# Routed experts over fixed DRAM regions: 39 tiles instead of 46, rows scattered back by their own number

## The chip, the cores and the metric

The kernel runs on one core of one Trainium2 chip, in one launch. The metric is the device time in microseconds; the kernel before takes 876.07 us (median of 3 runs, 875.59 to 878.25). Its engines are named as in the profile: PE multiplies matrices, DVE and ACT work on vectors, POOL also issues the indirect DMAs, SP issues most other DMAs.

## The reference

The input x has 4 sequences of 1024 tokens of 128 values. First `x = x + attention(layernorm(x))` with 16 heads of 8 values. Then `x = x + ffn(layernorm(x))`, a mixture of 8 experts with one expert per token and a shared expert:

```
scores = x @ router                       # 4096 x 8
gate   = sigmoid(score of the best expert)
h      = silu((gate*x) @ w1[e]) * ((gate*x) @ w3[e])      # 352 wide
routed = h @ w2[e]
out    = silu(x @ ws1) * (x @ ws3) @ ws2 + routed
```

Every token counts in exactly one expert. All of it is float32; how many tokens an expert gets is known only at run time.

## The kernel before

Tokens are worked on in 32 tiles of 128. Attention goes through 256 steps (16 groups of 16: four batch rows times four groups of heads); in its steps DVE takes the row maxima of the scores (`row_max`, line 1269), ACT the exponentials, PE scores and values. SP moves the next group's operands (`load_group`), the numerators and denominators of each half (`move_half`), and at the start of rows 1 to 3 it collects the heads of the row before (`gather_heads`, whose `den` load is waited for by DVE's `invert`). After each group of the first two rows, SP clears a share of the DRAM buffer x_sorted with zeros (`clear_rows`, line 474).

The experts come in two phases. When three quarters of the tokens (24 tiles) have left attention, near its end, they are counted per expert (`count_tokens` on PE), `expert_rows(0)` rounds each expert's count up to whole tiles of 128 rows, `token_rows(0)` gives each token its row in x_sorted, `tile_table(0)` gives each tile its expert, and POOL scatters the 24 tiles of gated tokens (line 672). The last 8 tiles follow behind attention in the same way, with rows of their own. Rounding up costs up to 7 tiles more than tokens fill in each phase: 24 + 7 = 31 slots early, 8 + 7 = 15 late, NT = 46.

Behind attention stands a stream of 78 tiles: 24 shared (the shared expert on a tile of tokens), 31 routed, 15 routed, 8 shared. All engines go through it in one order, written out by hand, by iterations u. For a routed slot j, in the iteration before its own:

- SP has loaded its 128 rows into `xs_sb` (`load_sorted`, line 535, a ring of two: load j waits for the transpose of slot j - 2).
- PE transposes them (`turn_x`, line 1117), ACT copies the result (line 850), DVE copies the expert's w1 and w3 (`copy_weights`, line 1462).

In iteration u PE does the six matmuls of the hidden layer (`hidden_routed` line 1148, `hidden_shared` line 1135; both wait until DVE's `gate_hidden` of tile u - 2 has read its buffer), ACT does silu (line 855), DVE the product (`gate_hidden`, line 1449). In iteration u + 2, as the last thing, PE does the output matmuls (`outputs`, line 1158); ACT copies y (`keep_y`, line 861) and SP stores it to y_sorted (`store_y`, line 540, issued five slots behind the loads). For a shared tile DVE adds y to x (line 1466).

Within an iteration PE's order is: transpose of the next slot, hidden layer of tile u, outputs of tile u - 2. So the outputs of slot j end in the iteration that began with the transpose of slot j + 3:

```
turn_x(STREAM[u + 1][1])
hidden_routed(u, i)
outputs(u - 2, *STREAM[u - 2])
```

The routed rows come back through POOL: once all 31 early slots are stored, it gathers the 24 early tiles by token (line 710), then, once all 46 are, the 8 late ones. `add_routed(k)` on DVE (line 1472) adds four tiles at a time to x; the first six parts stand in the iterations from `FINAL_FROM` (u of the first late shared tile, plus one), the last two at the end; SP stores them (line 553).

The iterations u = 20 to 25 also hold the late routing: choice, gates, counts, places (`PLACE_LAST` = 23) and table (`TABLE_LAST` = 25), mostly small steps of DVE one behind the other. POOL's program has, in order, the 24 early scatters, the normalising of the last tiles, the 8 late scatters, the gathers.

Of the kernel before, what the change touches and what calls it, by code (L numbers as in the profile page):

```python
# [6 lines left out]
F32 = mybir.dt.float32  # L7
# [5 lines left out]
P = 128  # L13
# [38 lines left out]
SLOTS = tuple(len(tiles) + E - 1 for tiles in PHASES)  # L52
FIRST_SLOT = 0, SLOTS[0]
NT = sum(SLOTS)

# [30 lines left out]
LAG = 5  # L86


def preln_attention_moe_kernel(nc, x_in, w_q, w_k, w_v, w_o, router, w1, w3, w2, ws1, ws3, ws2, out):
# [13 lines left out]
    x_sorted = nc.dram_tensor("x_sorted", (NT * P, D), F32, kind="Internal").ap()  # L103
    y_sorted = nc.dram_tensor("y_sorted", (NT * P, D), F32, kind="Internal").ap()

    with ExitStack() as ctx:
# [11 lines left out]
        attn = sb("attn", [P, T, D], F32)  # L118
        xnT = attn[:].rearrange("p t d -> p (t d)")
# [35 lines left out]
        gated = attn  # L155
# [9 lines left out]
        xs_sb = piece(2 * P, P)  # L165
        y_sb = piece(4 * P, P)
        silu_sb = piece(6 * P, FC * P)
        w13_copy = q_aug[:].rearrange("p a h s -> p (a h s)").bitcast(F32)[:, 0:2 * 2 * F].rearrange(
            "p (r n) -> p r n", r=2)
        gT_sb = piece(6 * P + 2 * FC * P + 2 * F, FC * P, 3)  # L170
        zeros = sb("zeros", [P, P], F32)
# [12 lines left out]
        place = sb("place", [P, n_early * E], F32)  # L184
        n_tiles = sb("n_tiles", [P, E], F32)
        last_tile = sb("last_tile", [P, E], F32)
        first_row = sb("first_row", [P, E], F32)
        tile_cmp = sb("tile_cmp", [1, SLOTS[0], E], F32)
        tile_sum = sb("tile_sum", [1, SLOTS[0]], F32)
        tile_expert = sb("tile_expert", [1, NT], mybir.dt.int32)  # L190
        row_f = sb("row_f", [P, T], F32)
# [90 lines left out]
        zero_rows = sem("zero_rows")  # L282
        stats2_done = sem("stats2_done")
# [21 lines left out]
        xs_loaded = [sem(f"xs_loaded{i}") for i in range(2)]  # L305
# [10 lines left out]
        y_stored = [sem(f"y_stored{i}") for i in range(2)]  # L316
# [86 lines left out]
        def _(sp):  # L403
# [64 lines left out]
            x_blocks = x_sorted.rearrange("(j p) d -> p j d", p=P)  # L468
# [34 lines left out]
            def batch_row(b, last):  # L503
                for g in range(NG):
# [17 lines left out]
                    if b < 2:  # L522
                        clear_rows(b * NG + g)
# [19 lines left out]
            for arrived, first, n, tiles in zip(scattered, FIRST_SLOT, SLOTS, PHASES):  # L543
                sp.wait_ge(arrived, 16 * len(tiles))
                for j in range(first, first + n):
                    load_sorted(j)
                    if j >= LAG:
                        store_y(j - LAG)
            for j in range(NT - LAG, NT):
                store_y(j)  # L550
# [6 lines left out]
        def _(pool):  # L557
# [57 lines left out]
            pool.wait_ge(w2_clear, 1)  # L615

# [58 lines left out]
            for n in range(ALL_STEPS):  # L675
# [12 lines left out]
                if n == SCATTER_AT:  # L688
# [6 lines left out]
                    for t in PHASES[0]:  # L695
                        scatter(t)
# [832 lines left out]
```

## Time and profile before

| | us |
|---|---|
| timed runs, median of 3 | 876.07 |
| the profiled execution | 882.81 |
| its span (first to last instruction) | 880.9 |
| PE busy in the span | 839.1 |
| DVE busy | 724.8 |
| ACT busy | 681.9 |
| POOL busy | 184.1 |

The profiled execution is a single one and somewhat longer than the timed ones. Times within it are counted from the span's start. A row of the timeline has start, duration, engine, line, operation, what it writes and reads, the count of merged instructions, and in brackets how long the engine was idle before and what released it. Matmul of float32 shows up as two rows of the instruction count for each one in the code.

### The profile page before, as it was taken

How to read it: one execution, taken by the hardware profiler on the slowest of the kernel's cores; microseconds unless marked ns; L12 is line 12 of the kernel's file. 1: busy time of each engine (PE TensorE's matmuls, PEld its weight loads, DVE VectorE, ACT ScalarE, POOL GpSimd, SP SyncE). 2: the span in 40 equal slices, each digit the busy share in tenths (PEclk: the TensorE clock that was granted, in tenths of full speed). 3: DMA queues.
4: the chain of work that ended last, by engine and by line, in shares of the span. 5: the costliest groups of instructions: out<-in, count | busy, mean ns of one | idle time of the engine just before them, and what ended most of it. 6: DMA issues, size and time to landing. Idle time of an engine off the chain costs nothing.

```text
span 880.9 us, 20759 instructions
## 1 busy us (share of the span) xinstructions
PE 839.1 (95%) x8034; PEld 365.6 (42%) x8034; DVE 724.8 (82%) x935; ACT 681.9 (77%) x1339; POOL 184.1 (21%) x360
## 2 busy tenths in 40 slices
PE   6899999999999999999999999999999989999997
PEld 4433222222223322222332222233223389999997
DVE  6997799999999999999999999999993044655545
ACT  3584799999997899999889999988999922444442
POOL 5264000000003100000410000041006604300175
PEclk9996799999999999999999999999999999999999
DMA  5653911302132030313202020300000120122235
GB/s 149 120 157 89 248 42 26 60 5 60 40 81 58 6 60 4 60 35 81 40 6 42 5 42 21 81 8 5 6 5 29 55 63 1 38 74 61 71 102 147
DMA packets 60401, 50.27 MB, mean 57 GB/s; under 512 B 11952, under 2 KB 49936, under 8 KB 60304
## 3 DMA queue, kind: packets, MB, share of 16 engines
q1 hardware_dynamic: 58088, 44.55, 21.3%
q0 software_dynamic: 2048, 4.20, 1.7%
q8 instruction: 65, 1.06, 0.5%
q14 instruction: 32, 0.26, 0.1%
q10 hardware_dynamic: 168, 0.20, 0.1%
HBM read 29.38 MB, written 19.14 MB: 55 GB/s over the span
## 4 chain that ended last, share of the span: by engine, by line
PE 46%; DVE 29%; issue 12%; POOL 6%; ACT 5%; DMA 1%; SPq 1%; POOLq 0%; DVEq 0%
DVE neg_max L1269 24%; PE ps L1023 15%; PE ps L968 13%; PE ps L1148 5%; POOL k_aug L710 3%; PE ps L1158 3%; ACT probs L797 3%; PE ps L954 3%; PE ps L1135 2%; PE ps L901 2%; POOL v_aug L595 1%; ACT o_rows L841 1%; PE ps L1051 1%; PE ps L906 1%; DVE stats L1197 1%
## 5 line engine op out<-in xcount | busy, mean ns | idle before, releaser
L1269 DVE TENSOR_REDUCE neg_max<-ps 128x1 f32<-128x1024 f32 x512 | 587.2, 1214 | 22.2 <-PE ps L954 21.3
L797 ACT ACTIVATE probs<-ps 128x512 f32<-128x512 f32 x1024 | 554.3, 598 | 41.7 <-PE ps L968 28.8
L1023 PE MATMUL ps<-probs,v_aug 128*32 128x256 f32 x4096 | 327.8, 392 | 12.3 <-ACT o_rows L841 5.9
L954 PE MATMUL ps<-k_aug,q_aug 48*128 48x512 bf16 x1024 | 310.2, 386 | 4.5 <-DVE neg_max L1269 3.0
L968 PE MATMUL ps<-q_aug,k_aug 51*128 51x512 bf16 x1024 | 307.8, 384 | 1.4 <-DVE max_parts L1291 1.0
L1023 PEld LDWEIGHTS ps<-probs,v_aug 128*32 128x32 f32 x4096 | 81.1, 108 | 221.9 <-issue 119.1
L968 PEld LDWEIGHTS ps<-q_aug,k_aug 51*128 51x128 bf16 x1024 | 61.0, 93 | 207.1 <-ACT probs L797 175.3
L1449 DVE TENSOR_TENSOR probs<-probs,ps 128x384 f32<-128x384 f32 x78 | 43.1, 554 | 101.6 <-ACT probs L855 37.8
L855 ACT ACTIVATE probs<-ps 128x384 f32<-128x384 f32 x78 | 38.1, 490 | 55.0 <-PE ps L1135 37.4
L1148 PE MATMUL ps<-probs,q_aug 128*128 128x128 f32 x552 | 69.3, 275 | 1.4 <-DVE q_aug L1462 1.3
L954 PEld LDWEIGHTS ps<-k_aug,q_aug 48*128 48x128 bf16 x1024 | 57.6, 94 | 26.5 <-DVE neg_max L1269 20.8
L622 POOL CAST max_split<-neg_max 128x32 bf16<-128x32 f32 x15 | 3.1, 209 | 308.2 <-DVE neg_max L1269 308.2
L1148 PEld LDWEIGHTS ps<-probs,q_aug 128*128 128x128 f32 x552 | 65.3, 192 | 1.8 <-ACT probs L850 1.5
L1158 PE MATMUL ps<-xn,probs 128*128 (+1 forms) x468 | 64.7, 275 | 0.0
L1158 PEld LDWEIGHTS ps<-xn,probs 128*128 128x128 f32 x468 | 58.4, 192 | 0.0
L1135 PE MATMUL ps<-x2nT,w 128*128 128x128 f32 x384 | 48.4, 276 | 0.3 <-DVE probs L1449 0.3
L710 POOL DMA_INDIRECT k_aug<-y_sorted,row x32 | 32.9, 1029 | 69.9 <-DMA y_sorted<-probs 60.5
L1135 PEld LDWEIGHTS ps<-x2nT,w 128*128 128x128 f32 x384 | 45.4, 192 | 0.9 <-issue 0.9
L861 ACT ACTIVATE probs<-ps 128x128 f32<-128x128 f32 x46 | 12.7, 277 | 39.1 <-PE ps L1158 38.2
L595 POOL COPY v_aug<-v_tok 128x64 f32<-128x64 f32 x64 | 12.1, 235 | 112.3 <-PE ps L1023 103.4
L672 POOL DMA_INDIRECT x_sorted<-attn,row x32 | 31.5, 983 | 15.6 <-issue 9.2
L1462 DVE COPY q_aug<-w 128x704 f32 x46 | 24.6, 534 | 11.0 <-issue 10.4
(125 smaller groups left out, 435.4 us busy)
## 6 DMA issues: line engine op xcount, KB each, us to landing
q_parts<-probs SPq DMA_DIRECT2D x24, 128.0 KB, 2.4
k_parts<-probs SPq DMA_DIRECT2D x24, 128.0 KB, 2.4
probs<-x_sorted SPq DMA_DIRECT2D x46, 64.0 KB
y_sorted<-probs SPq DMA_DIRECT2D x46, 64.0 KB
q_aug<-q_parts SPq DMA_DIRECT2D x30, 96.0 KB
k_aug<-k_parts SPq DMA_DIRECT2D x30, 96.0 KB
w<-L_ffn_w_eDF SPq DMA_DIRECT2D x2, 1408.0 KB, 8.1
x_sorted<-zeros SPq DMA_DIRECT2D x7, 384.0 KB, 2.8
```

The costliest lines, as they stand in the source:

```text
L672: pool.indirect_dma_start(out=x_sorted, out_offset=bass.IndirectOffsetOnAxis(ap=row[:, t:t + 1], axis=0), in_=gated[:, t, :], in_offset=No ...
L710: pool.indirect_dma_start(out=gathered[:, t, :], out_offset=None, in_=y_sorted[0:slots * P, :], in_offset=bass.IndirectOffsetOnAxis(ap=row ...
L797: act.activation(probs[:, n % 2, head_at(n, p), :], ps[:, ring_bank("scores", n, p), :], ACT.Exp).then_inc(exp_done, 1)
L855: act.activation(silu_sb[:, u % 2, :], ps[:, u % 2, 0:FC * P], ACT.Silu).then_inc(silu_done, 1)
L954: mm = pe.matmul(ps[:, tr_bank(w) + half, :], q_aug[rows, g % NG, pair, t * P:(t + 1) * P], k_aug[rows, g % NG, pair, half * CH:(half + 1) ...
L968: pe.matmul(ps[:, ring_bank("scores", n, place), :], k_aug[rows, g % NG, pair, t * P:(t + 1) * P], q_aug[rows, g % NG, pair, half * CH:(ha ...
L1023: mm = pe.matmul(ps[32 * j:32 * j + 32, ACC, queries], v_aug[:, g % 2, t, j, :], probs[:, n % 2, j, queries], start=(t == 0 and part == 0) ...
L1135: mm = pe.matmul(ps[:, 2 * k + p, c * P:(c + 1) * P], w13[:, f:f + P], x2nT[:, t * P:(t + 1) * P], start=True, stop=True)
L1148: mm = pe.matmul(ps[:, 2 * k + p, c * P:(c + 1) * P], w13_copy[:, j % 2, f:f + P], xT_sb[:, j % 2, :], start=True, stop=True)
L1158: mm = pe.matmul(ps[:, 6 + u % 2, 0:D], gT_sb[:, u % 3, c * P:(c + 1) * P], w2_sb[:, c * D:][:, bass.ds(col, D)], start=(c == 0), stop=(c ...
L1269: dve.tensor_reduce(neg_max[:, w // UNITS % 2, u:u + 1], ps[:, tr_bank(w):tr_bank(w) + 2, :], mybir.AxisListType.XY, ALU.max, negate=True) ...
L1449: dve.tensor_tensor(gT_sb[:, u % 3, :], silu_sb[:, u % 2, :], ps[:, 2 + u % 2, 0:FC * P], ALU.mult).then_inc(h_read, 1)
```

## The change

The sorted buffer becomes `x_region`: each expert has a fixed region of 4096 rows, and rows are 129 values long: the 128 of the token and, as an integer, its number. A token's row is now the expert's base plus its rank among all tokens of that expert, in both phases, so late tokens go on where the early ones ended. A tile is either full or open: of the early tokens at least 17 tiles are always full, whatever the counts, and these are the early slots; the 22 late slots take all the rest. NT = 39, and the stream is 24 shared, 17 routed, 22 routed, 8 shared.

The rows of a slot begin at a place known only at run time, `tile_base`, which SP reads into a register for each load. The 129th value of each row leaves the load with it, and POOL scatters the slot's y directly to the tokens' rows of a new DRAM tensor `routed`; numbers of 4096 or more (rows never filled) are out of bounds and skipped. Token numbers stay in the ring `xs_sb` until that scatter is done; both rings now have six places. The gathers of POOL become eight plain loads of SP, issued when all scatters have landed. The clearing writes all 263 blocks of the regions in 13 DMAs, with a number out of bounds in the 129th place. `expert_rows` goes; the table gets more steps.

```diff
+FULL_TILES = -(-(len(PHASES[0]) * P - E * (P - 1)) // P)
+NT = T + E - 1
+SLOTS = FULL_TILES, NT - FULL_TILES
+REGION = T * P
+REGIONS = E * REGION + (E - 1) * P
+Y_RING = 6
+CLEARS = 13
+CLEAR = -(-(REGIONS // P) // CLEARS)
...
             def clear_rows(k):
-                n = -(-NT // (2 * NG))
-                blocks = slice(k * n, min((k + 1) * n, NT))
-                sp.dma_start(x_blocks[:, blocks, :], zeros[:].rearrange("p (o d) -> p o d", o=1).broadcast_to(
-                    [P, blocks.stop - blocks.start, D])).then_inc(zero_rows, 16)
+                blocks = slice(k * CLEAR, min((k + 1) * CLEAR, REGIONS // P))
+                sp.dma_start(x_blocks[:, blocks, :], blank[:].rearrange("p (o d) -> p o d", o=1).broadcast_to(
+                    [P, blocks.stop - blocks.start, D + 1])).then_inc(zero_rows, 16)
...
-                    if b < 2:
+                    if at == 0:
+                        sp.wait_ge(consts, CONSTS)
+                    if b * NG + g < CLEARS:
                         clear_rows(b * NG + g)
...
-            def load_sorted(j):
-                if j >= 2:
-                    sp.wait_ge(xsT_psum, j - 1)
-                sp.dma_start(xs_sb[:, j % 2, :], x_sorted[j * P:(j + 1) * P, :]).then_inc(xs_loaded[j % 2], 16)
-            def store_y(j):
-                sp.wait_ge(y_copied, j + 1)
-                sp.dma_start(y_sorted[j * P:(j + 1) * P, :], y_sb[:, j % 2, :]).then_inc(y_stored[j % 2], 16)
+            def load_slot(j):
+                if j in FIRST_SLOT:
+                    phase = FIRST_SLOT.index(j)
+                    sp.wait_ge(scattered[phase], 16 * len(PHASES[phase]))
+                    sp.wait_ge(table_ready, phase + 1)
+                base = sp.value_load(tile_base[0:1, j:j + 1], min_val=0, max_val=REGIONS - P)
+                if j >= Y_RING:
+                    sp.wait_ge(y_stored[j % Y_RING], 16 * (j // Y_RING))
+                sp.dma_start(xs_sb[:, j % Y_RING, :], x_region[bass.ds(base, P), :]).then_inc(xs_loaded[j % Y_RING], 16)
...
+            for j in range(NT):
+                load_slot(j)
+            for r in range(Y_RING):
+                sp.wait_ge(y_stored[r], 16 * len(range(r, NT, Y_RING)))
+            routed_tiles = routed[0:T * P, :].rearrange("(t p) d -> p t d", p=P)
+            for k, tiles in enumerate(FINAL_PARTS):
+                sp.dma_start(gathered[:, tiles, :], routed_tiles[:, tiles, :]).then_inc(gathered_in[k], 16)
...
+            made(pool.iota(first_row[:], [[REGION, E]], base=0, channel_multiplier=0,
+                           allow_small_or_imprecise_dtypes=True))
+            made(pool.iota(blank[:, D:D + 1].bitcast(mybir.dt.int32), [[1, 1]], base=T * P, channel_multiplier=1))
+            made(pool.memset(used[:], 0.0))
...
+            pool.wait_ge(qk_psum, 2 * NCH)
+            pool.wait_ge(v_psum, NCH)
+            pool.iota(row_ids[:, :, D:D + 1].rearrange("p t o -> p (t o)").bitcast(mybir.dt.int32), [[P, T]], base=0,
+                      channel_multiplier=1).then_inc(ids_made, 1)
...
-                    pool.wait_ge(zero_rows, 16 * 2 * NG)
                     pool.wait_ge(rows_ready, 1)
+                    pool.wait_ge(ids_made, 1)
...
-            for tiles, slots in zip(PHASES, (SLOTS[0], NT)):
-                pool.wait_ge(y_stored[0], 16 * ((slots + 1) // 2))
-                pool.wait_ge(y_stored[1], 16 * (slots // 2))
-                for t in tiles:
-                    gather(t, slots)
+            for j in range(NT):
+                pool.wait_ge(y_copied, j + 1)
+                pool.indirect_dma_start(out=routed, out_offset=bass.IndirectOffsetOnAxis(
+                    ap=slot_ids[:, j % Y_RING, :], axis=0), in_=y_sb[:, j % Y_RING, :], in_offset=None,
+                    bounds_check=T * P - 1, oob_is_err=False
+                    ).then_inc(y_stored[j % Y_RING], 16)
...
                     if n == PLACE_AT:
-                        expert_rows(0)
                         token_rows(0)
                     if n == TABLE_AT:
-                        tile_table(0)
+                        full_tiles()
+                        tiles_used()
...
-                dve.wait_ge(gathered_in[k], 16 * (tiles.stop - tiles.start))
+                dve.wait_ge(gathered_in[k], 16)
...
                 if u == PLACE_LAST:
-                    expert_rows(1)
                     token_rows(1)
                 if u == TABLE_LAST:
-                    tile_table(1)
+                    open_tiles()
```

`full_tiles` and `open_tiles` find, from the counts, the expert and the first row of each slot in 10 and 14 steps of DVE (`tile_table` had 3), `tiles_used` takes 5 more between the two. `expert_rows` had 5.

## Rows read from the trace of the kernel before

**Rows 1.** The page's first line.
```profile
span 880.9 us, 20759 instructions
```
**Rows 2.** Windows: stretch, its length, busy us of each engine, granted clock, DMA share.
```profile
767.00:854.00 87.00, 86.97 (x780) 86.83 (x779) 44.79 (x84) 38.35 (x123) 20.76 (x21) 1.00 0.28 77
```
**Rows 3.** Timeline, one routed iteration: transpose, y copy, y store.
```profile
820.14 0.27 PE L1117 MATMUL ps<-ident,probs 128*128 128x128 f32 x1
...
822.46 0.28 ACT L861 ACTIVATE probs<-ps 128x128 f32<-128x128 f32 x1 [0.85 <-PE ps L1158]
...
822.76 0.32 SPq L540 DMA_DIRECT2D y_sorted<-probs  x1
```
**Rows 4.** Timeline, PE: transposes of slots 6 and 45.
```profile
771.40 0.27 PE L1117 MATMUL ps<-ident,probs 128*128 128x128 f32 x1
...
854.05 0.27 PE L1117 MATMUL ps<-ident,probs 128*128 128x128 f32 x1
```
**Rows 5.** Chain that ended last, in order of time: start, us, what.
```profile
831.24 1.53 DMA y_sorted<-probs
...
874.46 2.53 DMA k_aug<-y_sorted,row
```
**Rows 6.** Timeline, POOL: the first gather.
```profile
833.03 0.97 POOL L710 DMA_INDIRECT k_aug<-y_sorted,row  x1 [60.45 <-DMA y_sorted<-probs]
```
**Rows 7.** Timeline, late phase: DVE's places and POOL's scatters, first and last.
```profile
759.39 0.21 DVE L1380 TENSOR_TENSOR place<-counts,tile_rows 128x64 f32<-128x64 f32 x1
...
761.28 0.17 DVE L1397 CAST row<-row_f 128x8 uint32<-128x8 f32 x1
...
762.21 1.23 POOL L672 DMA_INDIRECT x_sorted<-attn,row  x1 [3.93 <-DVE row L1397]
...
771.62 0.96 POOL L672 DMA_INDIRECT x_sorted<-attn,row  x1 [0.30 <-issue]
```
**Rows 8.** DMA issues: out<-in, queue, count, KB each, median us to landing.
```profile
x_sorted<-zeros SPq DMA_DIRECT2D x7, 384.0 KB, 2.8
...
out<-x_sb SPq DMA_DIRECT2D x8, 256.0 KB, 2.4
...
x_sb<-L_attn_x SPq DMA_DIRECT2D x2, 256.0 KB, 3.1
...
x_sorted<-attn,row POOLq DMA_INDIRECT x32, 2.2
...
den<-o_dens SPq DMA_DIRECT2D x4, 64.0 KB, 2.0
...
x_sorted<-zeros SPq DMA_DIRECT2D x1, 256.0 KB, 2.5
```
**Rows 9.** Timeline: POOL's gathers beside DVE's weight copy.
```profile
838.39 0.94 POOL L710 DMA_INDIRECT k_aug<-y_sorted,row  x1 [0.30 <-issue]
...
839.56 0.53 DVE L1462 COPY q_aug<-w 128x704 f32 x1 [0.21 <-issue]
...
839.64 1.26 POOL L710 DMA_INDIRECT k_aug<-y_sorted,row  x1 [0.30 <-issue]
```
**Rows 10.** Timeline, the end: last y copy, shared tiles, adds.
```profile
862.40 0.28 ACT L861 ACTIVATE probs<-ps 128x128 f32<-128x128 f32 x1 [0.85 <-PE ps L1158]
...
863.80 0.56 DVE L1449 TENSOR_TENSOR probs<-probs,ps 128x384 f32<-128x384 f32 x1 [0.85 <-PE ps L1135]
...
866.22 1.50 PE L1135 MATMUL ps<-x2nT,w 128*128 128x128 f32 x12
...
877.08 0.69 DVE L1472 TENSOR_TENSOR x_sb<-k_aug,x_sb 128x512 f32<-128x512 f32 x1 [0.35 <-DMA k_aug<-y_sorted,row]
```
**Rows 11.** Timeline, start of batch row 1: clear, den load, its use.
```profile
236.64 0.44 SPq L474 DMA_DIRECT2D x_sorted<-zeros  x1
...
248.23 0.38 SPq L493 DMA_DIRECT2D den<-o_dens  x1
...
253.23 0.94 DVE L1305 RECIPROCAL rden<-den 128x128 f32<-128x128 f32 x1
```

More of the change, by code:

```diff
@@ L304, in preln_attention_moe_kernel @@
         scattered = [sem(f"scattered{i}") for i in range(2)]
-        xs_loaded = [sem(f"xs_loaded{i}") for i in range(2)]
+        xs_loaded = [sem(f"xs_loaded{i}") for i in range(Y_RING)]
         xsT_psum = sem("xsT_psum")
@@ L315, in preln_attention_moe_kernel @@
         y_copied = sem("y_copied")
-        y_stored = [sem(f"y_stored{i}") for i in range(2)]
+        y_stored = [sem(f"y_stored{i}") for i in range(Y_RING)]
         gathered_in = [sem(f"gathered_in{i}") for i in range(len(FINAL_PARTS))]
@@ L1116, in turn_x @@
                     pe.wait_ge(ffn_x_ready, j)
-                pe.transpose(ps[:, 4, 0:P], xs_sb[:, j % 2, :], ident[:]).then_inc(xsT_psum, 1)
+                pe.transpose(ps[:, 4, 0:P], xs_sb[:, j % Y_RING, 0:D], ident[:]).then_inc(xsT_psum, 1)
             expert = {}
@@ L1405, in tile_table, with slots_of @@
+            def slots_of(k):
+                n, slots = SLOTS[k], slice(FIRST_SLOT[k], FIRST_SLOT[k] + SLOTS[k])
+                cmp, sums, number = tile_cmp[:, 0:n, :], tile_sum[:, 0:n], tile_no[0:1, 0:n]
+                step(dve.tensor_tensor(cmp, number.rearrange("p (j o) -> p j o", o=1).broadcast_to([1, n, E]),
+                                       last_tile[:].rearrange("p (o e) -> p o e", o=1).broadcast_to([1, n, E]),
                                        ALU.is_ge))
                 step(dve.tensor_reduce(sums, cmp, AX.X, ALU.add))
[L1407 to L1408 removed]
+                step(dve.tensor_scalar(tile_expert[:, slots], sums, float(E - 1), None, ALU.min))
+                step(dve.tensor_tensor(cmp, cmp, jump[:].rearrange("p (o e) -> p o e", o=1).broadcast_to([1, n, E]),
+                                       ALU.mult))
+                step(dve.tensor_reduce(sums, cmp, AX.X, ALU.add))
+                step(dve.scalar_tensor_tensor(out=sums, in0=number, scalar=float(P), in1=sums, op0=ALU.mult, op1=ALU.add))
+                if k == 0:
+                    dve.tensor_scalar(tile_base[:, slots], sums, 0.0, None, ALU.add).then_inc(table_ready, 1)
+                else:
+                    lead = used[:, 0:1].broadcast_to([1, n])
+                    dve.scalar_tensor_tensor(out=tile_base[:, slots], in0=lead, scalar=float(P), in1=sums, op0=ALU.mult,
+                                             op1=ALU.add).then_inc(table_ready, 1)
@@ new lines, in full_tiles, with tiles_used @@
+            def full_tiles():
+                n = len(PHASES[0])
+                totals = counts[0:1, n * E:(n + 1) * E]
+                tiles_reached(totals, tile_rows[0:1, 1:n + 1], ALU.is_ge)
+                step(dve.tensor_tensor_scan(last_tile[:], ones[0:1, 0:E], n_tiles[:], 0.0, ALU.mult, ALU.add))
+                step(dve.tensor_scalar(jump[:], n_tiles[:], -float(P), float(REGION), ALU.mult, ALU.add))
+                slots_of(0)
+            def tiles_used():
+                n = len(PHASES[0])
+                done = used[:, 0:E]
+                step(dve.tensor_copy(seen[:], counts[0:1, n * E:(n + 1) * E]))
+                dve.tensor_tensor(first_row[:], first_row[:], counts[:, n * E:(n + 1) * E], ALU.add).then_inc(counts_free, 1)
+                dve.wait_ge(counts_free, 1)
+                step(dve.tensor_tensor(done, n_tiles[:], last_tile[:], ALU.subtract))
+                step(dve.tensor_scalar(done, done, float(FULL_TILES), 0.0, ALU.add, ALU.max))
+                step(dve.tensor_tensor(done, done, n_tiles[:], ALU.min))
@@ new lines, in open_tiles @@
+            def open_tiles():
+                n = len(PHASES[1])
+                step(dve.tensor_tensor(seen[:], seen[:], counts[0:1, n * E:(n + 1) * E], ALU.add))
+                tiles_reached(seen[:], tile_rows[0:1, :], ALU.is_gt)
+                step(dve.tensor_tensor(jump[:], used[:, 1:E + 1], n_tiles[:], ALU.subtract))
+                step(dve.tensor_scalar(jump[:], jump[:], float(P), float(REGION), ALU.mult, ALU.add))
+                step(dve.tensor_tensor(n_tiles[:], n_tiles[:], used[:, 0:E], ALU.subtract))
+                step(dve.tensor_tensor_scan(last_tile[:], ones[0:1, 0:E], n_tiles[:], 0.0, ALU.mult, ALU.add))
+                slots_of(1)
```

101 lines of the change are left out of this document (42 added, 59 removed).

## The prediction

> **What bounds the kernel now.** I read four views in this order. The page gives the span, 880.9 us, while the profiled execution took 882.81 us and the median of the timed runs is 876.07 us [rows 1]. I work with differences inside the span and put them on the median, so the 6.7 us between profiled execution and median do not enter. Second, the windows by stage: from 767 to 854 us, where the routed tiles run, PE is busy 86.97 of 87 us at a granted clock of 1.00, DVE and ACT about half, POOL a quarter, DMA 28% [rows 2]. The reader should see an engine with no gap, so a routed tile removed there gives back its full PE time. Third, the timeline of one such tile [rows 3]: the iteration begins with the transpose of the next slot's tokens at 820.14, the output matmuls end 2.28 us later, ACT copies y from +2.32 to +2.60, SP issues the store 0.02 us after. The transposes of slot 6 (771.40) and slot 45 (854.05) are 82.65 us apart, so a routed iteration costs 82.65/39 = 2.119 us [rows 4]. Fourth, the chain that ended last: in the last 50 us it runs from the store of slot 30 (831.24, landed 1.53 us later) through the 32 gathers of POOL to the last one's landing [rows 5]. PE and that queue finish nearly together.
>
> **The change, part by part.**
>
> *Seven tiles fewer.* Slots go from 31 + 15 = 46 to 17 + 22 = 39: 7 x 2.119 = **-14.8 us**, all on PE's path.
>
> *The ring of six, the new loop.* Before, load j waits for the transpose of slot j-2 and rows go out through SP. Now the slot's token numbers lie in xs_sb until its scatter has read them, so load j+6 waits until the scatter of y(j) has landed. That is a loop: output matmuls of slot j, ACT copy, POOL scatter, landing, SP load, landing, transpose of slot j+6. In PE's order the outputs of slot j stand in the iteration that begins with the transpose of slot j+3. So the loop has three iterations, 3 x 2.119 = 6.36 us, to hide in. Its length, counted from the transpose of j+3:
> - y copied: 2.60 [rows 3].
> - POOL wakes: the y store landed at 831.24 + 1.53 = 832.77, the first gather starts 833.03: 0.26 [rows 5, 6]. The first scatter of the late phase started 0.76 after its row numbers (761.28 + 0.17, 762.21), the upper end [rows 7]. I take 0.26: it is the case where POOL had an indirect DMA before it.
> - scatter, issue to landing: 2.2 [rows 8].
> - DVE's weight copy: POOL's DMA took 0.94 us at 838.39 and 1.26 us at 839.64, where the 0.53 us copy had just begun at 839.56 [rows 9]. The new scatters start about 0.4 to 0.5 us into an iteration, on that copy. I add 0.2 (bounds 0 and 0.3).
> - SP wakes and works out the address from a register: no row shows it; SP's wake is 0.02 [rows 3], DVE reaches its copy with a register offset some 0.2 us after its previous work. 0.15 (0.02 to 0.3).
> - load of 64 KB, issue to landing: 2.0 for the den load of that size, 3.1 for one of 256 KB among others [rows 8]; I take 2.1, nearer the load of its own size on a queue that is as empty. PE's wake 0.05.
> Sum 2.60 + 0.26 + 2.2 + 0.2 + 0.15 + 2.1 + 0.05 = **7.56 us** against 6.36. Lower end 2.60 + 0.26 + 2.2 + 0 + 0.02 + 1.9 + 0.02 = 7.0, the load a tenth under its row; upper end 2.60 + 0.76 + 2.4 + 0.3 + 0.3 + 2.5 + 0.1 = 8.96, the load midway between the two rows. Every third transpose pays the difference, so the tile costs 2.52 instead of 2.12 us. From slot 6 to slot 36 there are 10 turns of the loop: 10 x (7.56 - 6.36) = **+12.0 us** (6.4 to 26).
>
> One rule speaks to the DVE term. The Trainium skill (GPSIMD Engine Reference, Key points) says that GpSimd shares its SBUF interfaces with VectorE and is held up by a 2-port mode. The 0.32 us between the two gathers [rows 9] agrees; if every scatter met the full copy, the loop would be 7.66 us and its cost 13.0 us.
>
> *Entry into the loop.* POOL runs in program order: first the 8 late scatters, then y(0). The last late scatter starts at 771.62. DVE's five steps of expert_rows(1) go away, five of the nine between 759.39 and 761.45, so it comes 1.1 us earlier: 770.51. Two such DMAs start 0.96 + 0.30 = 1.26 apart, so y(0)'s starts at 771.77 [rows 7]. Then 2.2 landing, 0.15, 2.1, 0.05: slot 6 can be transposed at 776.27 and not at 771.40 [rows 4]: **+4.9 us**. Slots 7 and 8 are then on time, slot 9 is the first of the loop proper. The table at its later place has some 14 small DVE steps for 3, about 0.2 to 0.3 us each [rows 7], some 3 us more; a copy of weights has about 1.3 us of room, so PE loses near 2 us at the second or third routed tile, but slots 3 to 5 end before 776.27 anyway: nothing. Without the wait for slot 6 it would cost those 2 us less the 1.1 saved.
>
> *The end.* The POOL gathers go; SP now loads all rows once every scatter has landed, and DVE waits for the first part right behind the first shared tiles. With the shift so far (-14.8 + 12.0 + 4.9 = +2.1) the last y copy, before at 862.40, ends at 864.8; POOL +0.26, landing +2.2, SP +0.05: 867.3. A 256 KB transfer takes 2.4 to 3.1 [rows 8]; with 2.8 the rows are in at 870.1. DVE adds them (0.69) and only then does gate_hidden of the third shared tile (0.56) [rows 10], which PE's hidden of the fifth shared tile needs by 866.22 + 2.1 = 868.3: it comes at 871.4. **+3.1 us** (2.5 to 4.5). At the very end DVE waited 0.35 us for the last gather; that goes: **-0.35**.
>
> *The clears.* 8 DMAs become 13, each of 21 x 128 rows x 516 B = 1354.5 KB. 384 KB took 2.8 and 256 KB 2.5 us, so 128 KB more cost 0.3 [rows 8]: 2.8 + 7.6 x 0.3 = 5.1 us. They lie on SP's queue in attention. The tightest reader behind one is the den load at the start of rows 1 to 3: issued at 248.23, landed by 250.2, used by DVE at 253.23, so 3 us of room, and the clear before it is issued at 236.64 [rows 11]. With 5.1 us it is over before the loads that follow it. I take nothing; without that room see the third rival. The wait for the clears before the scatters goes, but they had landed long before. The three extra constants on POOL fall into its wait for v, the number iota into its wait between head groups: nothing. DVE's other steps of the early phase come after the last row_max: nothing.
>
> The Trainium skill (DMA: Bandwidth & Descriptors, How a descriptor splits into AXI transactions) has a row of bytes that does not start on 256 B read whole beats from the boundary below. Rows of 516 B mostly start off it; for 576 B the page counts 25 beats for 18. By it the clears' moving part would be up to 1.4 times mine, about 6.3 us, which still ends in time.
>
> **Sum:** -14.8 + 12.0 + 4.9 + 3.1 - 0.35 = +4.85, to 876.07 + 4.85 = **880.9 us** (span about 885.8).
>
> **Rivals.**
> 1. *The ring keeps pace.* If the loop fits into 6.36 us, only the entry (+4.9) and the end (+3.1 - 0.35) remain: -14.8 + 7.65 = -7.2, **868.9 us**. For it: PE has no gap now, and 2.1 us would be enough slack for one DMA. Against: copy, wake and scatter take 2.60 + 0.26 + 2.2 = 5.06 and leave 1.3 us for a load whose row has 2.0.
> 2. *The loop at its low end.* 7.0 us: 6.4 instead of 12.0: -0.8, **875.3 us**, no change. For it: SP's wakes are short and the queue is otherwise empty.
> 3. *The clears reach the critical path.* If rows of 516 B move at a quarter of the rate, a clear holds the queue 12.4 us, to about 250.5; loads and stores behind it bring the den rows at about 256.1, 2.9 us late, and DVE is the engine that leads there. Three row changes: about +8.4, **889.3 us**. It decides from about 2.5 times the moving time on. Against: DMA was only lightly busy and nothing shows such a rate.
> 4. *The loop at its upper end*, 8.5 us: 21.4 instead of 12.0, **890.3 us**.
>
> **Numbers.** Forecast (own range 877 to 886) 0.54; ring keeps pace 0.14; low end 0.16; clears 0.06; upper end 0.10. The measurement of this kernel can tell about 0.3%, 2.6 us. Faster: the first rival and a share of the second, 0.20. Within 0.3%: most of the second and the lower edge of the forecast, 0.17. Slower 0.63. The range reaches down into the first rival and up past the third and fourth: 871 to 892.
>
> **What would show it.** In the changed trace the first transposes of slots 6, 9, 12 wait for the load of their rows, every third one, about 1.2 us each; PE's share in the routed stretch falls below 0.9; the distance of transposes averages 2.5. SP's loads wait for the POOL scatter. Slot 6 is turned at about 776. DVE stands about 5 us in front of the first add of routed rows and PE about 3 us behind it. Attention ends at the same time as before. The prediction is wrong if the routed stretch is gapless, if the transposes are more than 2.8 us apart on average, or if the first routed tile comes later than 757 us.

## The result and the profile after

The changed kernel takes **907.25 us** (median of 4 runs, 903.67 to 910.23) against 876.03 of the kernel before on the same chip: a ratio of 1.0333 [1.0294, 1.0373]. The forecast was 880.9 us with a range of 871 to 892. Its direction was right and its size far too small; the result lies outside the range. The ratio is estimated from the single executions; it is not the quotient of the two medians, which is 1.0356 and lies in its interval. Ratios leave out executions in a slower state of the chip, such as one of 904.4 us with moved clears, while medians count them.

The page's first line of the changed kernel, to stand beside [rows 1]:

```profile
span 901.8 us, 20558 instructions
```

To see where the time went, I cut both spans at the same events: SP's load of the row maxima at the start of batch rows 1 to 3, the transposes of slots 0, 6 and the last, and the end. The timeline of SP in the kernel before has the first two of them here:

```profile
235.06 1.54 SPq L368 DMA_DIRECT2D q_aug<-max_parts  x2
...
274.42 1.55 SPq L368 DMA_DIRECT2D q_aug<-max_parts  x2
```

and in the changed kernel here:

```profile
227.88 1.55 SPq L383 DMA_DIRECT2D q_aug<-max_parts  x2
...
272.82 1.55 SPq L383 DMA_DIRECT2D q_aug<-max_parts  x2
```

Between the two lies the change from batch row 0 to row 1: 39.36 us before, 44.94 after. The other two row changes took 39.36 us each before, 42.90 and 42.78 after. The whole ledger, in us:

| stretch | before | after | difference | forecast |
|---|---|---|---|---|
| start to the maxima of row 1 | 235.06 | 227.88 | -7.2 | 0 |
| three row changes | 118.08 | 130.62 | **+12.5** | 0 |
| rest, to the transpose of slot 0 | 403.72 | 405.28 | +1.5 | 0 |
| slot 0 to slot 6 | 14.54 | 19.14 | **+4.6** | +4.9 |
| slot 6 to the last slot | 82.65 | 87.30 | -14.8 and **+19.5** | -14.8 and +12.0 |
| last transpose to the end | 26.85 | 31.58 | **+4.7** | +2.75 |

The first line is no part of the change: the profiled execution of the kernel before was itself 6.7 us longer than its median, and lost that time early. Without it the ledger gives +28.1, where the forecast had +4.85. The medians differ by 31.2, since the profiled execution of the changed kernel was the shortest of its four.

A second profiled execution of the changed kernel, of the last group of runs below, gives for the same six lines -7.5, +12.4, -0.5, +4.9, +18.3 beside the -14.8, and +6.1. A single line of the ledger is therefore good to about 2 us.

**Attention.** The page's list of DMA issues (queue, count, KB of one, median us to landing), as in [rows 8]:

```profile
x_region<-blank SPq DMA_DIRECT2D x12, 1354.5 KB, 12.3
...
probs<-x_region SPq DMA_DIRECT2D x39, 64.5 KB, 1.8
...
k_aug<-routed SPq DMA_DIRECT2D x8, 256.0 KB, 5.2
...
routed<-probs POOLq DMA_INDIRECT x39, 2.3
```

A clear takes 12.3 us and not 5.1. The waits of the changed kernel (who waits for what: us in total, times, longest) show who meets it. SP:

```profile
SPq L506 <- DMA o_dens<-o_rows: 12.4, 3, 5.7
```

and DVE, whose use of den showed no wait in [rows 11]:

```profile
DVE rden L1325 <- DMA den<-o_dens: 6.5, 3, 2.7
```

The timeline of the first row change, to hold against [rows 11]:

```profile
229.47 0.43 SPq L488 DMA_DIRECT2D x_region<-blank  x1
...
240.56 0.56 SPq L498 DMA_DIRECT2D o_dens<-o_rows  x1
...
246.37 0.39 SPq L507 DMA_DIRECT2D den<-o_dens  x1
...
248.82 0.95 DVE L1325 RECIPROCAL rden<-den 128x128 f32<-128x128 f32 x1 [2.69 <-DMA den<-o_dens]
...
250.91 0.61 PE L974 MATMUL ps<-k_aug,q_aug 48*128 48x512 bf16 x1 [3.16 <-DVE neg_max L1289]
```

The denominators' store is issued 11 us behind the clear, has landed by 5.8 us later (SP issues the den load at 246.37, and that load waits for it), and DVE stands 2.69 us. PE follows DVE and stands 3.16 us. Then the windows show the second half of the price (length; busy us of PE, PE's loads, DVE, ACT, POOL; granted clock; DMA share):

```profile
228.00:240.00 12.00, 11.62 (x128) 2.86 (x124) 11.91 (x11) 11.66 (x22) 0.76 (x4) 1.00 0.94 132
...
252.00:256.00 4.00, 4.00 (x28) 0.71 (x31) 2.46 (x3) 1.74 (x4) 0.00 (x0) 0.50 0.32 84
...
256.00:260.00 4.00, 3.82 (x36) 0.71 (x32) 3.29 (x3) 3.10 (x7) 1.37 (x2) 0.79 0.20 52
```

In the first window the 16 DMA engines are on average 94% busy at 132 GB/s. In the second, PE is busy the full 4 us at a granted clock of 0.50, that is 1.2 GHz, and now DVE and ACT starve behind it (2.46 and 1.74 us busy). PE had been at 1.00 until it stood. So a 2.7 us wait costs this row change 5.6 us.

**The ring.** The timeline of the changed kernel, one usual turn of the loop, as [rows 3] but with the new line numbers:

```profile
821.49 0.33 PE L1137 MATMUL ps<-ident,probs 128*128 128x128 f32 x1 [1.54 <-DMA probs<-x_region]
...
823.87 0.28 ACT L881 ACTIVATE probs<-ps 128x128 f32<-128x128 f32 x1 [0.85 <-PE ps L1178]
...
824.92 0.98 POOL L735 DMA_INDIRECT routed<-probs  x1 [2.90 <-ACT probs L881]
...
827.33 0.34 SPq L556 DMA_DIRECT2D probs<-x_region  x1
...
829.12 0.33 PE L1137 MATMUL ps<-ident,probs 128*128 128x128 f32 x1 [1.04 <-DMA probs<-x_region]
```

From transpose to the transpose three places on: 2.66 to the end of the copy, 0.77 until POOL starts, 2.41 until SP loads, 1.79 until PE turns the rows: 7.63 us. The loop of the next slot but one, in the same timeline:

```profile
825.80 0.27 PE L1137 MATMUL ps<-ident,probs 128*128 128x128 f32 x1
...
828.12 0.28 ACT L881 ACTIVATE probs<-ps 128x128 f32<-128x128 f32 x1 [0.85 <-PE ps L1178]
...
829.17 0.98 POOL L735 DMA_INDIRECT routed<-probs  x1 [1.14 <-ACT probs L881]
...
831.80 0.34 SPq L556 DMA_DIRECT2D probs<-x_region  x1
...
835.73 0.33 PE L1137 MATMUL ps<-ident,probs 128*128 128x128 f32 x1 [1.89 <-DMA probs<-x_region]
```

Here the stretch from the load's issue to the transpose takes 3.93 us, and the loop 9.93. Such slow landings, of the load or of the scatter, come in bursts about 14 us apart, which is every five or six slots (from about slot 14 on: scatter to load 3.13, 3.46, 3.52 us for the loops that start with y of slots 15, 20, 26; load to transpose 3.56, 3.93 and 3.18 for those of slots 14, 19 and 25). The 32 distances average 2.728 us: a loop of 8.18.

The window of the stretch, against [rows 2]: PE was busy 86.97 of 87 us before, now 72.70 of 88.

```profile
780.00:868.00 88.00, 72.70 (x609) 68.64 (x607) 34.23 (x64) 32.29 (x96) 31.39 (x32) 1.00 0.17 47
```

**The end.** The timeline of the last scatter, the loads of all routed rows, the first add, and the hidden layer of the fifth late shared tile, beside [rows 10]:

```profile
879.62 0.98 POOL L735 DMA_INDIRECT routed<-probs  x1 [1.02 <-ACT probs L881]
...
881.86 5.58 SPq L565 DMA_DIRECT2D k_aug<-routed  x8
...
884.76 0.69 DVE L1527 TENSOR_TENSOR x_sb<-k_aug,x_sb 128x512 f32<-128x512 f32 x1 [6.25 <-DMA k_aug<-routed]
...
886.06 2.90 PE L1155 MATMUL ps<-x2nT,w 128*128 128x128 f32 x12 [3.51 <-DVE probs L1504]
```

DVE stands 6.25 us in front of the add, PE 3.51 us behind it, and then the twelve matmuls that took 1.50 us take 2.90, at a granted clock of 0.50 again.

### The profile page after: what moved, and what is told of

Its sections match the earlier page's. It is cut to its first block, busy times and chain, and to the rows that moved or that the text cites. A ratio compares the mean times of both kernels' runs of the same rounds, so it can differ in the third digit from the quotient of the medians.

```text
span 901.8 us, 20558 instructions
## 1 busy us (share of the span) xinstructions
PE 832.4 (92%) x7901; PEld 355.0 (39%) x7901; DVE 720.7 (80%) x935; ACT 678.0 (75%) x1318; POOL 190.0 (21%) x371
## 4 chain that ended last, share of the span: by engine, by line
PE 43%; DVE 25%; issue 12%; DMA 9%; ACT 5%; SPq 3%; POOL 3%; DVEq 0%; POOLq 0%
DVE neg_max L1289 20%; PE ps L1043 14%; PE ps L988 12%; ACT probs L817 4%; PE ps L1155 3%; PE ps L1178 3%; PE ps L1168 3%; DMA probs<-x_region 3%; DMA routed<-probs 3%; PE ps L974 2%; DMA o_dens<-o_rows 2%; PE ps L921 1%; SPq L360 1%; ACT o_rows L861 1%; PE ps L1071 1%
## 5 line engine op out<-in xcount | busy, mean ns | idle before, releaser
L1043 PE MATMUL ps<-probs,v_aug 128*32 128x256 f32 x4096 | 330.7, 395 | 12.4 <-ACT o_rows L861 5.8
L1504 DVE TENSOR_TENSOR probs<-probs,ps 128x384 f32<-128x384 f32 x71 | 39.2, 554 | 116.2 <-PE ps L1168 52.5
L875 ACT ACTIVATE probs<-ps 128x384 f32<-128x384 f32 x71 | 34.7, 490 | 63.6 <-PE ps L1155 44.1
L974 PEld LDWEIGHTS ps<-k_aug,q_aug 48*128 48x128 bf16 x1024 | 57.9, 94 | 32.6 <-DVE neg_max L1289 28.1
L1168 PE MATMUL ps<-probs,q_aug 128*128 128x128 f32 x468 | 60.1, 279 | 3.5 <-DVE q_aug L1517 3.5
L1178 PE MATMUL ps<-xn,probs 128*128 (+1 forms) x426 | 59.8, 278 | 0.0
L1168 PEld LDWEIGHTS ps<-probs,q_aug 128*128 128x128 f32 x468 | 56.2, 194 | 3.9 <-issue 3.9
L1178 PEld LDWEIGHTS ps<-xn,probs 128*128 128x128 f32 x426 | 54.3, 196 | 0.0
L735 POOL DMA_INDIRECT routed<-probs x39 | 38.3, 981 | 64.0 <-ACT probs L881 63.6
L695 POOL DMA_INDIRECT x_region<-attn,row x32 | 31.4, 982 | 13.0 <-issue 8.9
L662 POOL TENSOR_TENSOR attnT<-attnT,inv 128x512 f32<-128x512 f32 x8 | 10.0, 1270 | 94.2 <-DMA inv<-o_invs 94.2
## 6 DMA issues: line engine op xcount, KB each, us to landing
x_region<-blank SPq DMA_DIRECT2D x12, 1354.5 KB, 12.3
probs<-x_region SPq DMA_DIRECT2D x39, 64.5 KB, 1.8
```

The lines of the kernel that those rows point to most:

```text
L695: pool.indirect_dma_start(out=x_region, out_offset=bass.IndirectOffsetOnAxis(ap=row[:, t:t + 1], axis=0), in_=row_ids[:, t, :], in_offset= ...
L735: pool.indirect_dma_start(out=routed, out_offset=bass.IndirectOffsetOnAxis(ap=slot_ids[:, j % Y_RING, :], axis=0), in_=y_sb[:, j % Y_RING, ...
L875: act.activation(silu_sb[:, u % 2, :], ps[:, u % 2, 0:FC * P], ACT.Silu).then_inc(silu_done, 1)
L974: mm = pe.matmul(ps[:, tr_bank(w) + half, :], q_aug[rows, g % NG, pair, t * P:(t + 1) * P], k_aug[rows, g % NG, pair, half * CH:(half + 1) ...
L1043: mm = pe.matmul(ps[32 * j:32 * j + 32, ACC, queries], v_aug[:, g % 2, t, j, :], probs[:, n % 2, j, queries], start=(t == 0 and part == 0) ...
L1168: mm = pe.matmul(ps[:, 2 * k + p, c * P:(c + 1) * P], w13_copy[:, j % 2, f:f + P], xT_sb[:, j % 2, :], start=True, stop=True)
```

## The experiments

The first theory: four separate costs on a saving of 14.8 us, namely the clears (through den and PE's clock), the ring, the entry with the table stall hidden behind it, and the adds at the end. Its main rival: the changed rows of 516 bytes or the new tensors slow the kernel everywhere, so that no single edit gives much back.

### Does the kernel before pay for the clears alone?

**Clears added to the kernel before**, on a tensor of their own. The kernel's own eight small clears (384 or 256 KB) stay, each right in front of one of the first eight added ones; SP also waits for the constants before the first.

```diff
+spare = nc.dram_tensor("spare", (263 * P, D + 1), F32, kind="Internal").ap()
...
+                    if b * NG + g < 13:
+                        clear_spare(b * NG + g)
```

> The kernel before, with the 13 clears of the changed kernel added on a spare tensor, at the same places in SP's order (its own seven small ones stay in front of them). Theory: the clears alone cost what attention lost, +14 us or a little more: about 890 us. Rival: attention lost its time to something else (waits of POOL, the number column): then 876 us, unchanged.

Measured: 893.4 us, 1.0214 [1.0191, 1.0236], against 875.05 on that chip: +18.4 for the clears alone, more than expected. Its waits have the one that the kernel before lacks:

```profile
DVE rden L1321 <- DMA den<-o_dens: 7.7, 3, 3.3
```

The three row changes take 45.02, 45.50 and 42.60, together 15.0 more than before. The first and third agree with the changed kernel's 44.94 and 42.78, the second is 2.6 us longer; one and the same row change varies by up to 3 us between profiled executions with the same clears (the third: 41.41 to 44.84). So the clears cost this much by themselves, without the ring or the scatters.

**Clears moved in the changed kernel**: ten instead of thirteen, and none behind the last group of a batch row (3, 7 and 11).

```diff
-CLEARS = 13
+CLEARS = 10
+CLEAR_AT = (0, 1, 2, 4, 5, 6, 8, 9, 10, 12)
...
-                    if b * NG + g < CLEARS:
-                        clear_rows(b * NG + g)
+                    if b * NG + g in CLEAR_AT:
+                        clear_rows(CLEAR_AT.index(b * NG + g))
```

> The changed kernel, but its clears stand behind the groups 0, 1, 2, 4, 5, 6, 8, 9, 10 and 12 (ten of up to 27 blocks, the same rows in all), so that none is issued just before a batch row changes. Theory: of the 31 us, about 12.6 are lost at the three row changes, where loads and stores queue behind a clear and DVE waits for the denominators; expected about 894.5 us and no wait of the reciprocal at L1325's place. Rival: clears of 516-byte rows cost by contention wherever they stand; then about 907 us, unchanged.

Measured: 888.25 us, 1.0152 [1.0108, 1.0197], against 907.25: -19.0. That is the upper end: the two stand beside different runs of the kernel before, their ratios differ by 1.8 parts in a hundred (16 us), and the profiled executions by 18.0 us. Each of its clears is even larger (1741.5 KB, 13.9 us), yet SP's timeline has the row change back at 39.36 us:

```profile
226.93 1.55 SPq L384 DMA_DIRECT2D q_aug<-max_parts  x2
...
266.29 1.56 SPq L384 DMA_DIRECT2D q_aug<-max_parts  x2
```

DVE never waits for den. The rows written are the same, in fewer and larger clears, so it is their place in attention that decides. In the profiles slot 0 comes 15.7 us earlier (748.10 for 763.78) and the ring gives 2.4.

### Is it the bytes or the rows' length?

**Rows of 512 bytes**, in the kernel before with added clears: the spare tensor is 128 wide.

```diff
-spare = nc.dram_tensor("spare", (263 * P, D + 1), F32, kind="Internal").ap()
+spare = nc.dram_tensor("spare", (263 * P, D), F32, kind="Internal").ap()
```

> The kernel before with the 13 clears on a spare tensor, but of rows of 512 bytes at a pitch of 512 instead of 516; the same number of rows, 0.8% fewer bytes. Theory A (row length off the grain is slow): a clear lands in about 5 us instead of 12.3, the den loads are no longer late, about 878 us. Theory B (number of rows or amount of data): still about 12 us each and about 893 us.

**Four rows in one piece**: 2064 bytes, a quarter as many pieces, in 14 clears instead of 13.

```diff
-spare_blocks = spare.rearrange("(j p) d -> p j d", p=P)
+spare_blocks = spare.rearrange("(j p r) d -> p j (r d)", p=P, r=4)
```

> The kernel before with clears on a spare tensor of the same rows of 516 bytes, but written four rows (2064 bytes) at a time, 14 clears of 1290 KB. Theory A' (cost per piece that is moved, or per ragged end): a clear lands in 5 to 7 us, about 880 us. Theory B' (amount of data only): about 12 us each and about 893 us.

The DMA issues, rows of 512 bytes:

```profile
spare<-blank SPq DMA_DIRECT2D x12, 1344.0 KB, 7.7
```

and pieces of 2064 bytes:

```profile
spare<-blank SPq DMA_DIRECT2D x13, 1290.0 KB, 6.7
```

With 512 bytes: 884.53 us, 1.0081 [1.0059, 1.0103]. With 2064 bytes: 876.85, 0.9997 [0.9981, 1.0013], nothing at all, and row changes of 39.36, 39.46 and 39.36 (its profiled execution, 885.73 us, is the longest of twelve, and lost its time before them). Per KB the clears take 9.1 ns for 516-byte rows, 5.7 for 512-byte rows and 5.2 for the pieces.

Neither theory of the 512-byte run held whole. More than half of the cost goes with the odd length. What is left stands in the first two row changes alone: 44.81 and 42.84, but 39.36 in the third. SP's timeline of that run shows the difference between them; first row change:

```profile
230.16 0.44 SPq L485 DMA_DIRECT2D x_sorted<-blank  x1
...
230.65 0.54 SPq L478 DMA_DIRECT2D spare<-blank  x1
```

and third:

```profile
547.75 0.44 SPq L478 DMA_DIRECT2D spare<-blank  x1
```

and DVE's wait comes twice, not three times:

```profile
DVE rden L1321 <- DMA den<-o_dens: 4.4, 2, 2.5
```

In the first two, the kernel's own small clear stands in front of the added one; in the third, the 512-byte clear is alone and costs nothing, where a 516-byte one alone cost 3.2 us in the run before and 3.4 in the changed kernel. The changed kernel has no small clears, so rows of 512 bytes might have cost it nothing either; no run tries that. With both clears in front of a row change, only the longer pieces cost nothing. The small clears are in the medians above too: without one in front, the added clears landed in 11.2 to 11.7 us (516 bytes), 6.7 to 7.1 (512 bytes) and 5.1 to 6.5 (pieces).

The Trainium skill (DMA: Bandwidth & Descriptors, Why small descriptors are slow) charges each packet about 3 cycles beside one for every 32 bytes; an estimate by it is 19/16 against 68/65 per byte for 512 and 2064 bytes, a ratio of 1.14, and the two rows of DMA issues above give 1.10: it agrees. Its rule on descriptors that start off 256 bytes, cited in the prediction, agrees in direction but not in size: at most 1.4 by the estimate there, where 12.3 against 7.7 is 1.6.

**Wide clears in the changed kernel**, behind the same groups as before, but 11 of them. The buffer grows by one block so that its rows divide by four, and `blank` holds four rows.

```diff
-CLEARS = 13
+CLEAR = 6
+CLEARS = -(-(REGIONS // P) // (4 * CLEAR))
...
-            x_blocks = x_region.rearrange("(j p) d -> p j d", p=P)
+            x_blocks = x_region.rearrange("(j p r) d -> p j (r d)", p=P, r=4)
```

> The changed kernel with nothing but the clears written four rows at a time. Theory: attention gets back what it lost, 12.5 us at the row changes and about 1.5 behind attention: 14 us less than the changed kernel, with the clears where they were. Rival: the moved clears helped by their place, not by what they occupy, and wide clears at the old place help less than half.

Measured: 890.79 us, 1.0165 [1.0120, 1.0209]: -16.2 against the changed kernel on that chip (907.0, the yardstick at the end), close to moving them. The DMA issue:

```profile
x_region<-blank SPq DMA_DIRECT2D x11, 1548.0 KB, 6.6
```

SP's timeline: 39.36 us again.

```profile
227.49 1.55 SPq L383 DMA_DIRECT2D q_aug<-max_parts  x2
...
266.85 1.55 SPq L383 DMA_DIRECT2D q_aug<-max_parts  x2
```

### How much is the ring?

**A ring of twelve**, y_sb placed in a free part of q_aug.

```diff
-Y_RING = 6
+Y_RING = 12
...
-        y_sb = piece(2 * P + 5 * FC * P, P, Y_RING)
+        y_sb = q_aug[:].rearrange("p a h s -> p (a h s)").bitcast(F32)[:, 4 * F:4 * F + Y_RING * P].rearrange(
+            "p (r n) -> p r n", r=Y_RING)
```

> The changed kernel with rings of 12 places for rows and y (y in the free part of q_aug). Theory: the loop over scatter and load (7.65 us at best, up to 9.9) has three iterations to hide in with six places and nine with twelve, so it stops binding; the routed tiles go back to 2.12 us each, and only the stall at the table of the late slots is left: about 20 us less, 887 us. Rival: what sets the pace is POOL's scatter or the DMA traffic itself, not the length of the loop: then transposes stay more than 2.5 us apart and the time above 897 us.

Measured: 882.88 us, 1.0104 [1.0054, 1.0154]: -24.4 against 907.25, about 20 us by the ratios. The timeline of PE, transposes of slots 6 and 38:

```profile
780.80 0.27 PE L1138 MATMUL ps<-ident,probs 128*128 128x128 f32 x1
...
848.61 0.27 PE L1138 MATMUL ps<-ident,probs 128*128 128x128 f32 x1
```

67.81/32 = 2.119 us, to the last digit the distance before [rows 4]. The window has no gap:

```profile
781.00:849.00 68.00, 68.00 (x612) 68.00 (x611) 34.63 (x65) 30.13 (x98) 31.42 (x32) 1.00 0.19 54
```

So the 19.5 us of the ledger are the ring's and nothing else's. The slot itself, the 129-value rows and the scatters cost nothing in this stretch. But slot 0 to slot 6 still takes 18.27 us: without the wait for slot 6 the table stall stands there.

**A ring of seven**, nothing else.

```diff
-Y_RING = 6
+Y_RING = 7
```

> The changed kernel with rings of 7 places. Theory: the loop gains one iteration to hide in, 4 x 2.12 = 8.48 us against a loop of 7.65 us when both DMAs land at their usual speed; only the slow landings (some 9 to 10 us) still cost: transposes 2.12 to 2.25 us apart, 15 to 19 us less than the changed kernel. Rival: the pace is set by something that does not depend on the ring's depth (traffic, POOL): then 2.7 us apart as with six.

Measured: 888.85 us, 1.0112 [1.0070, 1.0153]: -18 against 907.0 on that chip. Four iterations, 8.48 us, cover the usual loop of 7.63; the distances are 2.12 except for one of 2.6 to 3.3 every five or six slots, where a scatter-to-load stretch reached 3.78 to 4.13 us. The average is 2.281, just above what I expected. This is the cleanest view of the slow landings: seven places hide the loop but not them, twelve hide both. From the transpose of slot 0 to the end, the profiled executions are 16.5 us shorter with seven places and 20.0 with twelve.

### The end and the table

**The adds three iterations later.**

```diff
-FINAL_FROM = AT["shared", S_FIRST + S_MIDDLE] + 1
+FINAL_FROM = AT["shared", S_FIRST + S_MIDDLE] + 4
```

> The changed kernel with the first six adds of routed rows three iterations later. Theory: DVE no longer stands 6 us in front of the products that PE needs, PE's stall of 3.5 us and its slow matmuls after it go: about 4.5 us less, 902.5 us. Rival: the end waits for the eight loads and adds anyway, so the stall only moves behind the last matmul: unchanged, 907 us.

Measured: 901.6 us, 1.0300 [1.0247, 1.0352]; the last transpose to the end is 27.89 us instead of 31.58. The intervals of the two ratios (1.0300 and 1.0333) overlap, so it is the traces that show this step, not the times. The windows of that place, changed kernel:

```profile
881.00:886.00 5.00, 1.55 (x14) 1.36 (x13) 1.24 (x3) 0.49 (x1) 0.00 (x0) 0.97 0.59 170
...
886.00:889.00 3.00, 2.94 (x14) 2.97 (x15) 2.08 (x5) 0.49 (x1) 0.00 (x0) 0.50 1.09 304
```

and with the adds later:

```profile
881.00:886.00 5.00, 5.00 (x47) 5.00 (x47) 2.77 (x6) 1.28 (x3) 0.00 (x0) 1.00 0.62 174
```

PE is busy 1.55 of 5 us in the one and 5.00 of 5 in the other: the stall and its slow clock both go. The end still takes 1.0 us more than before (26.85), 0.4 of it in adds that now stand one behind the other and 0.6 in the last stores' landing.

**Clears moved, ring of twelve and adds later together.**

> The changed kernel with all three edits of the first experiments: clears away from the row changes, rings of 12, adds three iterations later. Theory: the three costs lie at different places and add up: of the 31 us, 12.6 to 19 at the row changes, 20 to 24 in the ring, 4.7 to 5.6 at the end; what stays is seven tiles less and some 5 us of stall at the table of the late slots: 862 to 868 us, faster than before. Rival: with one cost gone another wait takes its place (scatters behind scatters on POOL, the loads at the end): above 872 us.

Measured: 865.27 us, 0.9869 [0.9844, 0.9893]: faster than before. One gap is left, 6.32 us from the transpose of slot 4 to that of slot 5.

**The table's steps spread** over the iterations behind TABLE_LAST, on top of that: `open_tiles` now stops after each few steps (a Python `yield`) and goes on in the next iteration.

```diff
-                if u == TABLE_LAST:
-                    open_tiles()
+                if u == TABLE_LAST:
+                    table_parts = open_tiles()
+                if u >= TABLE_LAST:
+                    next(table_parts, None)
```

> As the kernel with the three edits, and the 14 DVE steps of the late table spread over six iterations instead of one. Theory: the 5 to 7 us between the transposes of slots 4 and 5 come from these steps standing in front of DVE's weight copy, PE then being slow behind the stall; spread out they fit into DVE's idle time: 4 to 5 us less than without, no distance of transposes above 3 us. Rival: that distance is made by POOL's late scatters or ACT, and the steps only coincide: no change.

Measured: **861.44 us**, 0.9819 [0.9797, 0.9840], another -3.8 and the fastest kernel of the study. The gap is gone: no distance is above 2.6 us. In the changed kernel it stood hidden; its timeline there:

```profile
774.74 0.17 DVE L1431 SCALAR_TENSOR_TENSOR tile_base<-used,tile_sum 1x22 int32<-1x22 f32 x1
...
775.56 0.53 DVE L1517 COPY q_aug<-w 128x704 f32 x1 [0.66 <-issue]
776.24 2.68 PE L1168 MATMUL ps<-probs,q_aug 128*128 128x128 f32 x12 [3.27 <-DVE q_aug L1517]
...
778.68 1.00 POOL L735 DMA_INDIRECT routed<-probs  x1 [0.30 <-issue]
```

DVE works on the table until 774.91, only then copies slot 4's weights, and PE stands 3.27 us; its next matmuls run slow. Slots 4 and 5 are 7.26 us apart. Yet slot 6's rows cannot come before the scatter of 778.68 has landed, so the gap costs almost nothing there.

**All of it with wide clears at the old places.**

> Rings of 12, adds three iterations later, table spread over iterations, and the clears written four rows at a time at the places of the changed kernel (11 of them). Theory: wide clears cost nothing even before a row change, so this equals the version with clears moved: 860 to 862 us. Rival: in this kernel something else reaches the den loads: 865 us and more.

Measured: 863.16 us, 0.9822 [0.9784, 0.9861], row changes of 39.36: the same ratio as with moved clears.

**The changed kernel once more**, as a yardstick for the last group.

> The changed kernel itself, on the chip of the three runs beside it: about 905 us.

Measured: 907.0 us, 1.0348 [1.0309, 1.0388]. The single steps add up. In parts of a hundred, each from the ratios of its own group: the wide clears take 1.83 (1.0348 to 1.0165), the ring 2.29 (1.0333 to 1.0104), the adds 0.33 (1.0333 to 1.0300), the table 0.50 (0.9869 to 0.9819), in all 4.95. From 1.0348 that leads to 0.985; measured is 0.982, within the intervals, which are 0.2 to 0.5 parts wide to either side at each step. Seven tiles less alone would be 0.983 (14.8 of 876 us). The rival of a cost everywhere falls: nothing of the loss is left over.

## Why the prediction was wrong

**Seven tiles fewer, -14.8: right.** The ring of twelve shows 2.119 us per slot.

**The clears, nothing: the step that failed most.** The step stretched the durations of 384 KB and 256 KB in rows of 512 bytes to 1354.5 KB: 5.1 us. Measured are 12.3 us in rows of 516 bytes. Even with rows of 512 bytes it was 6.7 to 7.7, since two small transfers whose durations lie 0.3 us apart say little about the rate of one several times as large. The list of DMA issues of the kernel before had a row of the right size, which the step did not use. It is a load in pieces of 1408 bytes, not a store, but its time lies near that of the 512-byte clears; and 512 KB already took longer than the slope gives (3.1 us):

```profile
w<-L_ffn_w_eDF SPq DMA_DIRECT2D x2, 1408.0 KB, 8.1
...
attnT<-o_nums SPq DMA_DIRECT2D x4, 512.0 KB, 3.7
```

The step also held that a clear of 5.1 us, issued at 236.64 [rows 11], is over before the loads that follow it. It would have landed at 241.7, and the first of these loads stood in the timeline before here:

```profile
239.00 0.32 SPq L343 DMA_DIRECT2D q_aug<-q_parts  x1
```

The third rival had the mechanism and nearly its numbers: den 2.9 us late, measured 2.7. Its clear, though, ended at about 250.5, 13.9 us after its issue and not the 12.4 that it names; measured are 12.3. I gave it 0.06 and priced it at 8.4. It cost 12.5 in the row changes, for a reason that the rival did not have: PE stood over 3 us and came back at a granted clock of 0.50. I had taken "nothing shows it" as evidence against its rate.

**The ring, +12.0: right in its mechanism, the size too small at +19.5.** The usual loop is 7.63 for 7.56 forecast. This is partly luck. POOL starts 0.77 us behind ACT's copy, not 0.26: the 0.26 came from a wake behind a DMA, the 0.76 of [rows 7] from one behind a computing engine, and that was the case at hand. The scatter until SP loads took 2.41 for 2.55, the load until PE turns the rows 1.79 for 2.15. Of the first, 0.2 was meant for DVE's copy. In the kernel before, ten of the eleven gathers that ran beside it took 1.10 to 1.28 us instead of 0.94, but here (824.02 to 824.55) it was over before the scatter of 824.92 began. No scatter met it, all 39 took 0.98 to 1.00 us, and the 0.2 us for their meeting was not paid. Ten turns of 7.63 would have cost 12.7. The other 6.8 of the 19.5 us are the term that the sum did not have: landings up to 2.3 us slower in about every second turn. In a loop without slack each of them is paid in full, and medians of landings hide them.

**The entry, +4.9: right (+4.6).** Slot 6 came 19.14 us after slot 0; worked out were 19.4. POOL's y(0) started 14.90 us after slot 0, as worked out. The cover for the table's steps held, but narrowly. Without the wait for slot 6 they cost 3.7 us (14.54 before, 18.27 with the ring of twelve), not the 0.9 written: again a stall of 3 us and then PE at a low clock (the window from 776 to 780 us has 0.57).

**The end, +2.75: +4.7.** The mechanism was right, with a term missing. POOL's wake was again 0.5 more, and the fifth shared tile's matmuls took 1.4 us more after PE's stall, at the low clock.

**The signs it named.** Every third transpose waits: yes (3.9, 3.28, 3.71 and 3.24 us up to slots 9, 12, 15 and 18, and 2.2 to 2.4 between them), by 1.1 to 1.8 us for the 1.2 expected. DVE stands 5 us in front of the first add and PE 3 behind it: yes, 6.25 and 3.51. PE's share in the stretch falls below 0.9: yes, 0.83. Distances average 2.5: no, 2.73. Attention ends at the same time: no, by 14 us, and that was the sign to look there first. The prediction also called itself wrong if the first routed tile came later than 757 us: it came at 763.78.

## What to carry to other kernels

Price a bulk transfer from a row of a similar size and, if there is one, the same length of run, or leave the price open to several times the guess; then look at what small store or load is issued into it and how much room its reader has. When slots of a ring are freed by a round trip through DRAM, count the trip's slowest landing against the ring's depth: here the one place more that covers the usual loop gave 16.5 of 20 us, and the rest took a deeper ring. And a stand of PE of some 3 us cost 1.4 to 1.8 times its length here (3.16 us cost 5.6, 3.27 cost 5.1, 3.51 cost 4.9), as the matmuls behind it ran at half clock.

## What the runs showed of the hardware

- Stores of about the same size into DRAM (1290 to 1355 KB) took 12.3 us in 516-byte rows, 7.7 in 512-byte rows and 6.7 in 2064-byte pieces. In 64.5 KB, 516-byte rows showed no such cost: a load 1.8 us, a scatter 2.3 for 2.2 before.
- PE's granted clock was about 0.5 for some 3 to 6 us after each stand of 3.2 to 3.5 us, at three places of one kernel; it was 1.00 before each. In the stretch of the ring, where PE stood up to 1.9 us at a time, it stayed at 1.00.
- POOL's indirect DMA started 0.76 to 0.79 us after ACT's copy in all 38 cases that waited for it, and 0.26 us after a DMA's landing in the one case at hand [rows 5, 6].
- Landings of small DMAs, 1.8 us (load) and 2.3 (scatter) in the median, were slow every five or six slots (about 14 us), with up to 3.9 us from the load's issue to the transpose. The queues that fetch instructions had 7 packets each in 100 us of that stretch, about as often; that is a coincidence in number, and no run here tells whether they are the cause. It stays open.
